# Attention's tail and the feed-forward start merged operation by operation, with reused memory written from the last scores on

## The chip, the cores and the metric

One core of a Trainium2 chip runs the whole program. The metric is the device time of one execution in microseconds (us). The engines are TensorE (PE), VectorE (DVE), ScalarE (ACT), GpSimd (POOL) and SyncE (SP, which here only issues DMAs).

## The reference

A decoder layer over x of 8 sequences of 256 tokens, 128 wide: causal self-attention with 16 heads of 8, cross-attention over a context of the same shape with 16 heads of 8, then a feed-forward part which is itself two layers of windowed attention (8 heads of 64, windows of 64, rotary turns, normalized q and k) and a gated hidden layer of 341.

```python
x = _layernorm(x + attn(x, Wq, bq, ...))                 # 16 heads, causal
x = _layernorm(x + xattn(x, ctx, ctx, Wq, bq, ...))      # 16 heads, over the context
# the feed-forward part, for l in range(2), on xl = x:
h = shift_token(xl)
q, k, v = split(h @ wqkv[l], 3)
q, k = rotary_xpos(l2norm(q) * q_scale[l], l2norm(k) * k_scale[l])
xl = xl + local_attention(q, k, v) @ wo[l]
h = layernorm(shift_token(xl)) * ln_g[l] + ln_b[l]
a, g = split(h @ w1[l] + b1[l], 2)
xl = xl + (a * gelu(g)) @ w2[l] + b2[l]
# and at the end
x = _layernorm(x + xl)
```

## The kernel before

**Two programs, one order per engine.** `attention_programs` and `ffn_programs` each give one `step(b)` function per engine, and each step is an order written out by hand: it calls operations such as `score_pair(b - 1, 4)` or `project(b, 0)`, each for one batch of 256 tokens, staggered by their lags. Attention counts M = 16 batches (8 of self-attention, then 8 of cross-attention), the feed-forward part V = 16 (8 per layer). Engines meet at semaphores only; each engine runs its instructions in the order in which they are written.

**What sets the order.** One loop per engine runs over s; in each turn it calls attention's `step(s)` and then the feed-forward `ffn_step(s - FFN_AT)`. With `FFN_AT = M + 3` the feed-forward step 0 comes behind attention's step 19, in which its last operations lie:

```python
M = 2 * B
FFN_AT = M + 3
END = FFN_AT + V + 9
for s in range(-3, END):
    step(s)
    ffn_step(s - FFN_AT)
```

**Attention.** `score_pair(m, u)` (lines 375 and 386 for the matmuls) makes the transposed scores of pair u of batch m and the plain scores of a later pair; DVE takes the maxima (L650), ACT the exponentials (`exps`, L568) out of one pair of PSUM banks, so that the next transposed scores wait for the last exponential. `values` (L442), `out_transposes` (L464), `normalize` (L681, L683), `context_transposes` (L471), `project_out` (L477), `residual` (L691), `statistics` (L697, L701), `roots` (L584, L586) and POOL's `normed` (L284) follow. The last `normed` makes the semaphore `x_normed` reach M; waiting for that is `over`:

```python
def over(eng):
    eng.wait_ge(x_normed, M)
```

**The feed-forward part.** For each batch: `in_transposes` (L1263), `high` (ACT, L1498) and `low` (DVE, L1672) split the input in two parts, `project` (t = 0, 1; L1269) makes q and k by six matmuls of 512 columns, `values_in` (L1269 too) v by three; `square` (L1505), `turn_cos` (L1684), `turn_sin` (L1692) and `sum_squares` (L1702) turn and measure q and k, `inverses` (L1514, L1517) gives inverse norms, POOL adds, caps and scales (`add_q` L1163, `add_k` L1170, `cap` L1178, `scale_q` and `scale_k` L1181). `turn_over` (L1302) transposes q and k, `scores` (L1318, L1328), `exps` (L1529), `prob_transposes` (L1341), `values` (L1354), `out_transposes` (L1364) and `project_out` (L1373) are the windowed attention; hidden norm, up-projections and down-projection come from step 5 on. `copy_values` is a pair of DMAs (L1097, L1099) of v to its place for the window behind, read by `values`.

**Memory.** The late tensors of the feed-forward part (`q_tok`, `k_tok`, `qT`, `kT`, `v_tok`, `v_back` and so on) lie in the memory of attention's tensors. Before their first write every engine waits for `over`. POOL clears some of them first (`clear`, L1154), and SP's `late_loads` brings in `wo`, `w2` and `w1` behind these clears, in feed-forward step 1. `split_later` spreads the splitting of weights in a high and a low part (lines 866, 870, 879, 883) over POOL's steps 0 to 3, and 5 and 6; `load_hidden(1)` fetches the second layer's `w1` in SP's step 4.

Of the kernel before, what the change touches and what calls it, by code (L numbers as in the profile page):

```python
# [160 lines left out]
def attention_programs(nc, sh, attn, weights, ctx):  # L161
# [104 lines left out]
    end.over, end.bank_free = over, bank_free  # L266

    def gpsimd(eng):
        def add_bias(m):
            st, n = m // B, m % B  # L270
            if st == 0:
                sh.wait_x(eng, n)
            else:
                eng.wait_ge(x_normed, n + 1)
            wait_bank(eng, emptied_of=[("wo", m - 2)])
            for t in range(NT):
                add = eng.tensor_tensor(x_res[:, m % 2, t, :], sh.x[:, n * NT + t, :], attn[st].bias[:, :],
                                        ALU.add)
# [41 lines left out]
        return step  # L320

    def tensor(eng):
# [202 lines left out]
        return step  # L525

    def scalar(eng):
# [104 lines left out]
        return step  # L632

    def vector(eng):
# [105 lines left out]
        return step  # L740
# [193 lines left out]
def ffn_programs(nc, sh, weights, memory, attn_memory, ctx_late, attn_end, out_d):  # L934
# [154 lines left out]
    def sync(eng):  # L1089
        def copy_values(v):  # L1090
# [4 lines left out]
            if v == 0:  # L1095
                eng.wait_ge(pool_set, CLEARS)
# [36 lines left out]
        return step, finish  # L1133

    def gpsimd(eng):
# [9 lines left out]
        def clear():  # L1145


            attn_end.over(eng)
            clears = [(v_tok[:, :, :, :, FD:FD + 1], 1.0), (kT[:, :, :, 2, :], 0.0), (v_back[64:128, :, 0, :, :], 0.0),
                      (hid[64:128, 2, :], 0.0),  # L1150
                      (weights.w2[0][64:128, 2, :], 0.0), (weights.w2[1][64:128, 2, :], 0.0)]
            for n, (where, value) in enumerate(clears):
                wait(eng, pool_set, n)
                eng.memset(where, value).then_inc(pool_set, 1)  # L1154
            eng.wait_ge(pool_set, len(clears))
            eng.memset(hid[96:97, 2, :], 1.0).then_inc(pool_set, 1)
            eng.wait_ge(pool_set, CLEARS)
# [63 lines left out]
        def step(b):  # L1221
            if b == -1:
                clear()
# [8 lines left out]
            weights.split_later(eng, 3 * (b - 0) + 0)  # L1232
# [8 lines left out]
            weights.split_later(eng, 3 * (b - 0) + 1)  # L1241
# [8 lines left out]
            weights.split_later(eng, 3 * (b - 0) + 2)  # L1250
        return step, clear_early

    def tensor(eng):
# [51 lines left out]
        def scores(v, g):  # L1305
# [4 lines left out]
            if v == 0 and g == 0:  # L1310
                attn_end.bank_free(eng, 2)
                eng.wait_ge(mask_set, 1)
                eng.wait_ge(pool_set, CLEARS)
# [165 lines left out]
        return step  # L1479

    def scalar(eng):
# [37 lines left out]
        def exps(v, g):  # L1519
# [4 lines left out]
            if v == 0 and g == 0:  # L1524
                attn_end.over(eng)
# [19 lines left out]
        def evac_turned(v, what, t):  # L1545
# [3 lines left out]
            if v == 0:  # L1549
                attn_end.over(eng)  # L1550
# [9 lines left out]
        def evac_values(v, t):  # L1560
# [3 lines left out]
            if v == 0:  # L1564
                attn_end.over(eng)
# [91 lines left out]
        return step  # L1657

    def vector(eng):
# [54 lines left out]
        def normalize(v, g):  # L1714
# [3 lines left out]
            if v == 0 and g == 0:  # L1718
                attn_end.over(eng)
# [140 lines left out]
        return step, set_mask  # L1860

    return sync, gpsimd, tensor, scalar, vector


def build(nc, args, out):
# [6 lines left out]
    with stack:  # L1872
# [31 lines left out]
        def attn_sb(name, shape, dt=F32):  # L1904
# [78 lines left out]
        FFN_AT = M + 3  # L1983
        END = FFN_AT + V + 9

        with nc.Block() as block:
            @block.sync
            def _(eng):
                step, finish = ffn_sync(eng)
# [9 lines left out]
                for s in range(-1 + FFN_AT, END):  # L1999
                    step(s - FFN_AT)  # L2000
# [3 lines left out]
            def _(eng):  # L2004
                step, (ffn_step, clear_early) = attn_gpsimd(eng), ffn_gpsimd(eng)
                clear_early()
                for s in range(-3, END):
                    step(s)
# [5 lines left out]
                    ffn_step(s - FFN_AT)  # L2014

            @block.tensor
            def _(eng):
                step, ffn_step = attn_tensor(eng), ffn_tensor(eng)
                for s in range(-3, END):
                    step(s)  # L2020
# [3 lines left out]
                    ffn_step(s - FFN_AT)  # L2024

            @block.scalar
            def _(eng):
                eng.preload_act_table_set("natural_log_exp_and_others")
                step, ffn_step = attn_scalar(eng), ffn_scalar(eng)
                for s in range(-3, END):  # L2030
                    step(s)
                    ffn_step(s - FFN_AT)

            @block.vector
            def _(eng):
                step, (ffn_step, set_mask) = attn_vector(eng), ffn_vector(eng)
# [72 lines left out]
```

## Time and profile before

| | us |
|---|---|
| median of 3 runs | 651.74 |
| lowest, highest | 651.58, 654.46 |
| the profiled execution | 650.03 |
| its span in the profile | 648.3 |
| PE, PE weight load busy | 592.0, 450.9 |
| DVE, ACT, POOL busy | 481.8, 479.7, 327.4 |

Busy times are sums over the span, and PE's weight loads run beside its matmuls. Times within the span count from its start; in them the attention part ends near 299 us and the feed-forward part begins there.

### The profile page before, as it was taken

What the parts mean: (1) busy time and instruction counts of PE and PEld (TensorE: products, weight loads), DVE (VectorE), ACT (ScalarE), POOL (GpSimd) and SP (SyncE); (2) the same over time, 40 slices, a digit from 0 to 9 for tenths busy, and PEclk for the clock granted to TensorE, in tenths of its full rate; (3) what the DMA queues carried; (4) which work ended last, traced back from release to release, by engine and by line L of the source; (5) the groups of instructions that cost most, each with busy time, mean ns of one, the idle gap of its engine ahead of it and who ended that gap; (6) DMA issues with size and microseconds to landing.
All of it is one profiled execution on the core that took longest, in us unless ns stands there. A gap on an engine that the chain in (4) does not pass through costs nothing.

```text
span 648.3 us, 18293 instructions
## 1 busy us (share of the span) xinstructions
PE 592.0 (91%) x6866; PEld 450.9 (70%) x6866; DVE 481.8 (74%) x966; ACT 479.7 (74%) x1033; POOL 327.4 (51%) x413
## 2 busy tenths in 40 slices
PE   2889999999999999874899999999999999999865
PEld 1556777776666666543678888887888888887754
DVE  2277777778988888844688887887878787877554
ACT  0357777777888888762588889799797997969552
POOL 4023444444222222116997698666766666766240
PEclk9989999999999999987799999999999999999998
DMA  2700000000000100002111111011111011111011
GB/s 77 219 1 3 3 1 3 3 1 3 2 2 1 51 2 2 2 1 65 37 27 37 46 31 31 5 28 31 30 31 23 11 30 31 30 31 31 6 38 32
DMA packets 22034, 16.81 MB, mean 26 GB/s; under 512 B 9098, under 2 KB 19132, under 8 KB 21948
## 3 DMA queue, kind: packets, MB, share of 16 engines
q1 hardware_dynamic: 21222, 15.31, 9.3%
q8 instruction: 56, 0.92, 0.6%
q10 hardware_dynamic: 726, 0.33, 0.2%
q14 instruction: 30, 0.25, 0.1%
HBM read 7.15 MB, written 1.05 MB: 13 GB/s over the span
## 4 chain that ended last, share of the span: by engine, by line
PE 81%; ACT 7%; issue 4%; DVE 4%; DMA 1%; POOL 0%; POOLq 0%; SPq 0%; DVEq 0%; ACTq 0%
PE banks L1269 11%; PE banks L442 8%; PE banks L386 6%; PE banks L356 6%; PE banks L1354 5%; PE banks L1341 5%; PE banks L1302 5%; PE banks L1391 5%; PE banks L1373 4%; PE banks L1328 4%; PE banks L397 3%; PE banks L1410 3%; PE banks L344 2%; PE banks L1318 2%; PE banks L464 2%
## 5 line engine op out<-in xcount | busy, mean ns | idle before, releaser
L650 DVE TENSOR_REDUCE attn_negmax<-banks 128x4 f32<-128x1024 f32 (+1 forms) x128 | 136.8, 1085 | 23.0 <-PE banks L397 18.3
L568 ACT ACTIVATE attn_probs<-banks 128x1024 f32<-128x1024 f32 (+1 forms) x128 | 117.5, 918 | 18.9 <-PE banks L386 15.2
L1269 PE MATMUL banks<-ffn_wqkvS,ffn_hT 128*128 128x512 f32 x288 | 83.1, 427 | 8.1 <-DVE ffn_by_sin L1692 4.9
L295 POOL TENSOR_SCALAR_AFFINE_SELECT attn_probs<-attn_probs 128x512 f32<-128x512 f32 x64 | 40.8, 638 | 92.5 <-ACT attn_probs L568 92.5
L284 POOL TENSOR_SCALAR x_all<-attn_y,attn_mv,attn_rstd 128x128 f32<-128x128 f32 x32 | 25.2, 798 | 103.3 <-ACT attn_rstd L586 90.5
L1529 ACT ACTIVATE ffn_probs<-banks,ffn_negmax 128x128 f32<-128x128 f32 x256 | 73.1, 376 | 2.2 <-DVE ffn_negmax L1710 2.0
L386 PE MATMUL banks<-attn_qm,attn_ks 32*128 32x256 f32 (+1 forms) x512 | 62.6, 321 | 5.3 <-ACT attn_probs L568 2.8
L1269 PEld LDWEIGHTS banks<-ffn_wqkvS,ffn_hT 128*128 128x128 f32 x288 | 53.6, 199 | 18.7 <-issue 4.8
L442 PE MATMUL banks<-attn_probs,va 128*32 128x256 f32 (+1 forms) x1024 | 62.5, 362 | 3.4 <-issue 2.9
L375 PE MATMUL banks<-attn_ks,attn_qs 32*128 32x256 f32 (+1 forms) x512 | 62.9, 323 | 0.3 <-ACT attn_qs L538 0.3
L386 PEld LDWEIGHTS banks<-attn_qm,attn_ks 32*128 32x128 f32 x512 | 38.7, 185 | 30.1 <-issue 13.8
L1163 POOL TENSOR_TENSOR ffn_q_sum<-ffn_by_cos,ffn_by_sin 128x512 f32<-128x512 f32 x32 | 40.9, 1277 | 26.3 <-DVE ffn_by_sin L1692 26.1
L1710 DVE TENSOR_REDUCE ffn_negmax<-banks 128x4 f32<-128x512 f32 x64 | 44.0, 688 | 12.5 <-PE banks L1328 12.4
L1536 ACT ACTIVATE ffn_probsT<-banks 128x512 f32<-128x512 f32 x48 | 28.7, 599 | 32.9 <-PE banks L1341 32.8
L442 PEld LDWEIGHTS banks<-attn_probs,va 128*32 128x32 f32 x1024 | 28.3, 109 | 24.5 <-issue 10.5
L1684 DVE TENSOR_TENSOR ffn_by_cos<-banks,ffn_rot 128x1024 f32<-128x1024 f32 x32 | 38.9, 1215 | 8.1 <-ACT ffn_squares L1505 8.1
L1170 POOL TENSOR_TENSOR ffn_k_sum<-ffn_by_cos,ffn_by_sin 128x512 f32<-128x512 f32 x32 | 41.0, 1282 | 6.5 <-DVE ffn_by_sin L1692 5.6
L356 PE MATMUL banks<-attn_hi,expander 128*128 128x256 f32 x128 | 39.1, 330 | 3.3 <-DVE attn_lo L640 1.8
L1391 PE MATMUL banks<-ffn_hn,ffn_w1S 128*128 128x512 f32 (+1 forms) x144 | 40.2, 423 | 1.0 <-issue 1.0
L1692 DVE TENSOR_TENSOR ffn_by_sin<-banks,ffn_rot 128x512 f32<-128x512 f32 x64 | 40.9, 679 | 0.0
L1354 PEld LDWEIGHTS banks<-ffn_v_back,ffn_probsT 128*64 128x64 f32 x512 | 32.3, 137 | 11.9 <-issue 10.5
L1341 PE MATMUL banks<-ident,ffn_probs 128*128 128x128 f32 x256 | 40.0, 279 | 0.0
(180 smaller groups left out, 1552.9 us busy)
## 6 DMA issues: line engine op xcount, KB each, us to landing
ffn_v_back<-ffn_v SPq DMA_DIRECT2D x16, 260.0 KB, 3.3
ffn_v_back<-ffn_v SPq DMA_DIRECT2D x16, 130.0 KB, 3.1
ffn_wqkv<-in_L_ffn_wqkv_dram SPq DMA_DIRECT2D x2, 768.0 KB, 5.3
out_dram<-x_all SPq DMA_DIRECT2D x4, 256.0 KB, 2.3
h<-h SPq DMA_DIRECT2D x16, 63.5 KB
ctx_all<-in_ctx_dram SPq DMA_DIRECT2D x1, 768.0 KB, 7.0
x_all<-in_x_dram SPq DMA_DIRECT2D x1, 512.0 KB, 4.6
ffn_wo<-in_L_ffn_wo_dram SPq DMA_DIRECT2D x2, 256.0 KB
```

Of the source, the lines that this page charges most:

```text
L356: mm = eng.matmul(at(use)[:, gi * T:gi * T + T], expander[:, w, e, at_g:at_g + 4, :].rearrange("p j c -> p (j c)"), part[:, w, :], start=( ...
L375: mm = eng.matmul(S[u % 2][jj][:, gi * T:gi * T + nk], qs[p:p + 32, m % 2, 2 * gp + gi, t * P:t * P + P], ks[p:p + 32, m % 2, 2 * gp + gi, ...
L386: mm = eng.matmul(TB[jj][:, gi * T + q0:gi * T + T], ks[p:p + 32, m % 2, 2 * gp + gi, t * P:t * P + P], qm[p:p + 32, m % 2, 2 * gp + gi, q ...
L442: mm = eng.matmul(at(use)[32 * c:32 * c + 32, q0:T], va[:, m % 2, t, 4 * (2 * gp + gi) + 2 * jp + jj, :], probs[:, 2 * p + t, jj, gi, q0:T ...
L568: eng.activation(probs[:, u, :, :, q0:T], sh.banks[1][:, :].rearrange("p (b a q) -> p b a q", b=2, a=2)[:, :, :, q0:T], ACT.Exp, scale=SM_ ...
L650: eng.tensor_reduce(negmax[:, m % 2, t, 8 * gp:8 * gp + 8] .rearrange("p (a c b) -> p c b a", c=2, b=2)[:, jp, :, :], sh.banks[2 * (u % 2) ...
L1269: mm = eng.matmul(out, hT[:, v % 2, f, t * P:t * P + P], weights.wqkvS[v // B][:, e, column:column + INNER], start=(i == 0), stop=(i == 2))
L1341: tr = eng.transpose(at(use)[:, k * P:k * P + P], probs[:, g % 2, k, :], sh.ident[:, :])
L1354: mm = eng.matmul(at(use)[64 * wl:64 * wl + 64, nth * (FD + 1):(nth + 1) * (FD + 1)], probsT[:, g % 2, k, 64 * wl:64 * wl + 64], (v_back, ...
L1391: mm = eng.matmul(at(use)[0:HIDS[j], :], weights.w1S[l][:, e, a:a + HIDS[j]], hn[:, q % 2, f, :], start=(i == 0), stop=(i == 2))
L1529: ex = eng.activation(probs[:, g % 2, 2 * hb + ii, :], S[hb][:, ii * P:ii * P + P], ACT.Exp, bias=negmax[:, g % 2, hb, ii:ii + 1])
L1710: eng.tensor_reduce(negmax[:, g % 2, :, :], sh.banks[1][:, :].rearrange("p (b h a k) -> p b h a k", b=2, h=2, a=2) [:, :, 0, :, :], AX.X, ...
```

## The change

Attention's last steps (15 to 19) and the feed-forward steps -1 to 2 are no longer two blocks: each of PE, ACT, DVE and POOL gets a function in which the same operations stand in one mixed order (`tensor_handover`, `scalar_handover`, `vector_handover`, `gpsimd_handover`). DVE's goes to its step 0 only. The `step` functions now return their operations by name for this. Behind the handover the feed-forward steps run as before.

A second wait, `scored`, stands beside `over`: all transposed scores have been made. Attention's tensors are allocated in another order, so that those that nobody reads after the last scores lie lowest, and the first feed-forward tensors lie on them; these wait for `scored`. POOL's clears are cut in two, three in `clear_first` (behind `scored`) and four in `clear_rest` (behind `over`, at the end of POOL's handover). SP issues `copy_values(0)`, then `late_loads`, and only then its steps; the splits of weights come three steps later, and so does SP's load of the second `w1`.

```diff
+    def scored(eng):
+        eng.wait_ge(st_done, 8 * M)
...
-            if b == 1:
-                late_loads()
-            elif b == 4:
+            if b == 7:
                 weights.load_hidden(eng, 1)
             if has(b - 3):
                 shift_mid(b - 3)
-            if has(b - 1):
+            if b - 1 > 0 and has(b - 1):
                 copy_values(b - 1)
...
+        def clear_first():
+            attn_end.scored(eng)
+            eng.memset(v_tok[:, :, :, :, FD:FD + 1], 1.0).then_inc(pool_set, 1)
+            eng.wait_ge(pool_set, 1)
+            eng.memset(kT[:, :, :, 2, :], 0.0).then_inc(pool_set, 1)
+            eng.wait_ge(pool_set, 2)
+            eng.memset(v_back[64:128, :, 0, :, :], 0.0).then_inc(pool_set, 1)
+            eng.wait_ge(pool_set, 3)
+        def clear_rest():
             attn_end.over(eng)
+            for n, where in enumerate((hid, weights.w2[0], weights.w2[1])):
+                eng.memset(where[:, 2, :], 0.0).then_inc(pool_set, 1)
+                eng.wait_ge(pool_set, 4 + n)
             eng.memset(hid[96:97, 2, :], 1.0).then_inc(pool_set, 1)
             eng.wait_ge(pool_set, CLEARS)
...
-            weights.split_later(eng, 3 * (b - 0) + 0)
+            weights.split_later(eng, 3 * (b - 3) + 0)
...
+def tensor_handover(a, f):
...
+    a.values(14, 3)
+    a.score_pair(15, 2)
+    f.in_transposes(0)
+    a.max_transposes(15, 1)
+    a.score_pair(15, 3)
+    a.score_pair(15, 4)
+    a.out_transposes(14, 1)
+    f.project(0, 0)
+    a.score_pair(15, 5)
+    a.values(15, 0)
+    a.context_transposes(14)
+    f.in_transposes(1)
+    f.values_in(0, 0)
+    a.score_pair(15, 6)
+    a.values(15, 1)
+    a.score_pair(15, 7)
+    a.out_transposes(15, 0)
+    f.project(0, 1)
+    a.project_out(14)
+    a.values(15, 2)
+    a.values(15, 3)
+    f.values_in(0, 1)
+    a.out_transposes(15, 1)
+    f.values_in(1, 0)
+    a.context_transposes(15)
+    f.project(1, 0)
+    f.in_transposes(2)
+    a.project_out(15)
+    f.turn_over(0, "q", 0)
+    f.turn_over(0, "k", 0)
+    f.scores(0, 0)
+    f.turn_over(0, "k", 1)
+    f.project(1, 1)
+    f.turn_over(0, "q", 1)
+    f.scores(0, 1)
...
+def scalar_handover(a, f):
...
+    a.exps(15, 2)
+    a.roots(13)
+    f.high(0)
+    a.exps(15, 3)
+    a.exps(15, 4)
+    f.square(0, 0)
+    a.exps(15, 5)
+    a.evac_out(15, 0)
+    a.evac_context(14)
+    a.exps(15, 6)
+    a.evac_out(15, 1)
+    f.high(1)
+    a.exps(15, 7)
+    f.inverses(0, 0)
+    f.square(0, 1)
+    a.evac_out(15, 2)
+    a.evac_out(15, 3)
+    a.roots(14)
+    f.evac_values(0, 0)
+    f.evac_values(0, 1)
+    f.inverses(0, 1)
+    a.evac_context(15)
+    f.square(1, 0)
+    f.high(2)
+    f.evac_turned(0, "q", 0)
+    a.roots(15)
+    f.evac_turned(0, "k", 0)
+    f.evac_values(1, 0)
+    f.inverses(1, 0)
+    f.exps(0, 0)
...
+def vector_handover(a, f):
...
+    a.less_maxima(15, 1)
+    f.low(0)
+    a.normalize(14, 1)
+    f.turn_cos(0, 0)
+    f.sum_squares(0, 0)
+    f.turn_sin(0, 0)
+    f.low(1)
+    a.normalize(15, 0)
+    a.residual(14)
+    a.statistics(14)
+    f.turn_cos(0, 1)
+    f.sum_squares(0, 1)
+    f.turn_sin(0, 1)
+    a.normalize(15, 1)
+    a.residual(15)
+    a.statistics(15)
...
+def gpsimd_handover(a, f):
...
+    f.add_q(0, 0)
+    f.add_k(0, 0)
+    f.cap(0, 0)
+    f.clear_first()
+    f.scale_q(0, 0)
+    f.scale_k(0, 0)
+    a.normed(14)
+    a.add_bias(15)
...
+    a.normed(15)
...
+    f.add_q(2, 0)
+    f.clear_rest()
...
-                for s in range(-1 + FFN_AT, END):
-                    step(s - FFN_AT)
+                copy_values(0)
+                late_loads()
+                for b in range(-1, END):
+                    step(b)
...
+                tensor_handover(a, f)
+                for b in range(3, END):
+                    f.step(b)
```

## Rows read from the trace of the kernel before

**Rows 1.** The page: busy us, share of the span and instructions of each engine.

```profile
PE 592.0 (91%) x6866; PEld 450.9 (70%) x6866; DVE 481.8 (74%) x966; ACT 479.7 (74%) x1033; POOL 327.4 (51%) x413
```

**Rows 2.** Stretches: length, busy us (x instructions) of each engine, TensorE clock, DMA share, GB/s.

```profile
280.00:285.00 5.00, 2.81 (x30) 1.66 (x31) 1.34 (x5) 3.33 (x6) 2.40 (x4) 0.97 0.01 3
285.00:290.00 5.00, 4.87 (x42) 2.20 (x34) 0.01 (x1) 3.45 (x6) 0.00 (x0) 0.68 0.00 0
...
295.00:300.00 5.00, 1.31 (x8) 0.89 (x8) 1.83 (x7) 1.53 (x5) 2.86 (x5) 0.84 0.00 0
300.00:305.00 5.00, 3.35 (x8) 2.27 (x8) 0.93 (x2) 1.66 (x3) 4.48 (x9) 0.50 0.34 97
...
315.00:320.00 5.00, 2.89 (x31) 1.97 (x29) 3.90 (x5) 3.12 (x8) 4.55 (x6) 0.89 0.16 42
320.00:325.00 5.00, 5.00 (x42) 3.74 (x40) 3.38 (x6) 3.70 (x11) 4.83 (x6) 0.77 0.01 2
...
340.00:360.00 20.00, 20.00 (x261) 16.52 (x260) 17.21 (x31) 17.32 (x47) 14.84 (x15) 1.00 0.17 42
380.00:400.00 20.00, 20.00 (x261) 16.60 (x260) 16.59 (x34) 17.76 (x46) 17.61 (x20) 1.00 0.12 26
```

**Rows 3.** Timeline of PE: start, us, engine, line, operation, count [idle before, releaser].

```profile
277.60 1.07 PE L442 MATMUL banks<-attn_probs,va 128*32 128x256 f32 x16
278.85 0.50 PE L386 MATMUL banks<-attn_qm,attn_ks 32*128 32x256 f32 x4 [0.17 <-ACT attn_probs L568]
...
280.53 0.50 PE L386 MATMUL banks<-attn_qm,attn_ks 32*128 32x256 f32 x4 [0.34 <-ACT attn_probs L568]
...
284.40 1.66 PE L442 MATMUL banks<-attn_probs,va 128*32 128x256 f32 x16
...
288.71 0.50 PE L386 MATMUL banks<-attn_qm,attn_ks 32*128 32x256 f32 x4
...
300.23 2.93 PE L1269 MATMUL banks<-ffn_wqkvS,ffn_hT 128*128 128x512 f32 x6 [3.22 <-DVE ffn_hT L1672]
...
313.37 1.63 PE L1269 MATMUL banks<-ffn_wqkvS,ffn_hT 128*128 128x512 f32 x6 [0.70 <-DVE ffn_by_sin L1692]
...
338.24 0.60 PE L1302 MATMUL banks<-ident,ffn_k_tok 128*128 128x128 f32 x4
...
344.10 0.27 PE L1354 MATMUL banks<-ffn_v_back,ffn_probsT 128*64 128x65 f32 x1
```

**Rows 4.** Timeline of ACT, same columns.

```profile
279.45 1.02 ACT L568 ACTIVATE attn_probs<-banks 128x1024 f32<-128x1024 f32 x1 [0.33 <-PE banks L386]
...
298.53 0.75 ACT L1498 ACTIVATE ffn_hT<-banks 64x256 fp32r<-64x256 f32 x2
303.19 1.02 ACT L1505 ACTIVATE ffn_squares<-banks 128x1024 f32<-128x1024 f32 x1 [3.91 <-PE banks L1269]
```

**Rows 5.** Timeline of DVE, same columns.

```profile
290.00 0.26 DVE L681 RECIPROCAL attn_rden<-banks 128x16 f32<-128x16 f32 x1 [5.99 <-PE banks L464]
...
304.25 1.23 DVE L1684 TENSOR_TENSOR ffn_by_cos<-banks,ffn_rot 128x1024 f32<-128x1024 f32 x1 [4.08 <-ACT ffn_squares L1505]
305.39 1.28 DVE L1692 TENSOR_TENSOR ffn_by_sin<-banks,ffn_rot 128x512 f32<-128x512 f32 x2
```

**Rows 6.** Timeline of POOL, same columns.

```profile
301.16 0.96 POOL L1154 MEMSET ffn_v_back<- 64x1040 f32 x1
...
315.35 1.18 POOL L870 TENSOR_SCALAR ffn_wqkvS<-ffn_wqkv 128x384 fp32r<-128x384 f32 x1
...
335.96 1.04 POOL L1181 TENSOR_TENSOR ffn_k_tok<-ffn_k_sum,ffn_inv 128x512 f32<-128x512 f32 x1
```

**Rows 7.** Timeline of SP, and DMA issues from 295 to 350 us: count, size, landing.

```profile
303.24 0.38 SPq L846 DMA_DIRECT2D ffn_w<-in_L_ffn_w_dram  x1
...
306.11 0.39 SPq L850 DMA_DIRECT2D ffn_wo<-in_L_ffn_wo_dram  x1
...
ffn_v_back<-ffn_v SPq DMA_DIRECT2D x2, 260.0 KB, 3.3
```

More of the change, by code:

```diff
@@ L318, in step @@
                 select(b - 1, 6)
-        return step
+        ops = Shared()
+        ops.step = step
+        ops.add_bias = add_bias
+        ops.normed = normed
+        ops.select = select
+        return ops
     def tensor(eng):
@@ L630, in step @@
                 evac_out(b - 1, 2)
-        return step
+        ops = Shared()
+        ops.step = step
+        ops.evac_context = evac_context
+        ops.evac_expanded = evac_expanded
+        ops.evac_out = evac_out
+        ops.evac_values = evac_values
+        ops.exps = exps
+        ops.roots = roots
+        return ops
     def vector(eng):
@@ L738, in step @@
                 maxima(b, 2)
-        return step
+        ops = Shared()
+        ops.step = step
+        ops.less_maxima = less_maxima
+        ops.low = low
+        ops.maxima = maxima
+        ops.normalize = normalize
+        ops.residual = residual
+        ops.spread_maxima = spread_maxima
+        ops.statistics = statistics
+        return ops
     return end, gpsimd, tensor, scalar, vector
@@ L1478, in step @@
                 turn_over(b - 1, "q", 1)
-        return step
+        ops = Shared()
+        ops.step = step
+        ops.in_transposes = in_transposes
+        ops.out_transposes = out_transposes
+        ops.prob_transposes = prob_transposes
+        ops.project = project
+        ops.scores = scores
+        ops.turn_over = turn_over
+        ops.values = values
+        ops.values_in = values_in
+        return ops
     def scalar(eng):
@@ L1656, in step @@
                 roots(b - 4)
-        return step
+        ops = Shared()
+        ops.step = step
+        ops.evac_T = evac_T
+        ops.evac_turned = evac_turned
+        ops.evac_values = evac_values
+        ops.exps = exps
+        ops.high = high
+        ops.inverses = inverses
+        ops.square = square
+        return ops
     def vector(eng):
@@ L1859, in step @@
                 low_hidden(b - 4)
-        return step, set_mask
-    return sync, gpsimd, tensor, scalar, vector
+        ops = Shared()
+        ops.step = step
+        ops.low = low
+        ops.sum_squares = sum_squares
+        ops.turn_cos = turn_cos
+        ops.turn_sin = turn_sin
+        ops.set_mask = set_mask
+        return ops
+    return sync, gpsimd, tensor, scalar, vector
+def tensor_handover(a, f):
+    a.values(13, 1)
+    a.max_transposes(14, 0)
+    a.score_pair(13, 7)
+    a.out_transposes(13, 0)
+    a.expand(15, "k", 0)
+    a.score_pair(14, 0)
+    a.project_out(12)
+    a.values(13, 2)
+    a.expand(15, "q", 0)
+    a.score_pair(14, 1)
+    a.values(13, 3)
+    a.score_pair(14, 2)
+    a.values_in(15)
+    a.max_transposes(14, 1)
+    a.score_pair(14, 3)
+    a.expand(15, "q", 1)
+    a.expand(15, "k", 1)
+    a.score_pair(14, 4)
+    a.out_transposes(13, 1)
+    a.score_pair(14, 5)
+    a.values(14, 0)
+    a.context_transposes(13)
+    a.score_pair(14, 6)
+    a.values(14, 1)
+    a.max_transposes(15, 0)
+    a.score_pair(14, 7)
+    a.out_transposes(14, 0)
+    a.score_pair(15, 0)
+    a.project_out(13)
+    a.values(14, 2)
+    a.score_pair(15, 1)
+    a.values(14, 3)
[33 more added lines that the diff above has]
+    f.scores(0, 1)
+    f.prob_transposes(0, 0)
+    f.turn_over(1, "q", 0)
+    f.values_in(1, 1)
+    f.scores(0, 2)
+    f.prob_transposes(0, 1)
+    f.turn_over(1, "k", 0)
+    f.project(2, 0)
+    f.values(0, 0)
+    f.values(0, 1)
+    f.scores(0, 3)
+    f.prob_transposes(0, 2)
+    f.out_transposes(0, 0)
+    f.scores(1, 0)
+    f.prob_transposes(0, 3)
+    f.in_transposes(3)
+    f.values(0, 2)
+    f.project(2, 1)
+    f.values(0, 3)
+    f.scores(1, 1)
+    f.turn_over(1, "q", 1)
@@ new lines, in gpsimd_handover @@
+def gpsimd_handover(a, f):
+    a.add_bias(12)
+    a.normed(12)
+    a.add_bias(13)
+    a.normed(13)
+    a.add_bias(14)
+    f.add_q(0, 0)
[6 more added lines that the diff above has]
+    a.add_bias(15)
+    f.add_k(0, 1)
+    f.cap(0, 1)
+    f.add_q(0, 1)
+    f.scale_k(0, 1)
+    f.scale_q(0, 1)
+    a.normed(15)
+    f.add_q(1, 0)
+    f.cap(1, 0)
+    f.add_k(1, 0)
+    f.scale_q(1, 0)
+    f.scale_k(1, 0)
+    f.add_k(1, 1)
+    f.add_q(1, 1)
+    f.cap(1, 1)
+    f.scale_q(1, 1)
+    f.add_q(2, 0)
+    f.clear_rest()
```

195 lines of the change are left out of this document (137 added, 58 removed).

## The prediction

> **What bounds the kernel now.** Read first the busy line of the page [rows 1]: TensorE (PE) is busy 592.0 of 648.3 us. The stretches [rows 2] show where it isn't: of every 5 us PE is busy 2.81 from 280, 4.87 from 285 (at a granted clock of 0.68), 1.31 from 295, 3.35 from 300 (clock 0.50) and 2.89 from 315 us. Behind the valley PE is full: 20.00 of 20 at 340 to 360 and again at 380 to 400, at clock 1.00. So a gain can come from that valley alone, and what shortens it is kept, since behind it PE sets the pace.
>
> Then the timelines, engine by engine. PE [rows 3]: the last steps of attention are a ring of two engines, four score matmuls, one exponential, and again: starts at 278.85 and 280.53, so 1.68 us, which is 0.50 of PE, 1.02 of ACT [rows 4] and two hand-overs of 0.08. The last scores start at 288.71 and end at 289.2. After them outputs, residual and statistics follow one another with little beside them. The first projection of the feed-forward part stands at 300.23, that of batch 1 (`project(1, 0)`) at 313.37, and the first instruction of its step 3, from which on PE's order is the same in both kernels (`turn_over(1, "k", 1)`), at 338.24. DVE had nothing to do for 5.99 us before 290.00 and for 4.08 before 304.25 [rows 5]. Of the 59.4 us from 278.85 to 338.24, PE's own work at 2.4 GHz is about 35 (an estimate, each operation of the list once by its fast length: 11 of attention, 24 of the feed-forward part, among it six projections of 1.4, that is the 1.63 at 313.37 without the overlap with its neighbour). 24 us is the most that merging can give.
>
> **The merge, followed.** Up to 278.85 nothing differs. I take each engine's new order and let an instruction start when its engine and its inputs are free, with durations of before.
>
> Attention's tail gets longer. PE: `in_transposes(0)` adds 0.4; it waits for the last maxima, as the max transposes behind it do anyway, so its wait costs nothing. ACT: `high(0)`, 0.75 [rows 4], stands ahead of `exps(15, 3)`, and the ring slips by 0.5. PE: `project(0, 0)`, at 283.8, stands ahead of the scores of pair 5, and `square(0, 0)`, 1.02 [rows 4], ahead of their exponential; values, transposes and a value projection stand ahead of pair 6. At full clock the last scores would end at 290.4. Now the clock: PE was granted 1.2 GHz from about 284.4 (sixteen value matmuls took 1.66 us, where they took 1.07 at 277.60 [rows 3]), after a stretch in which it was busy 2.81 of 5 [rows 2], and this stretch stays nearly as empty. A granted clock of 0.97 over 5 us and of 0.68 over the next 5 means 3.5 us at half speed. As they fall on `project(0, 0)`, I book 1.5: last scores end at 291.9, 2.7 later than now.
>
> From there to `project(1, 0)`: output transposes 0.6, `project(0, 1)` 1.4, `square(0, 1)` 1.02 with 0.3 behind the first inverse norms, DVE's `statistics(14)` in front 0.7, then `turn_cos` 1.23, `turn_sin` 1.28 [rows 5] and `sum_squares`, which reads as much as `turn_cos` and gets 1.2, with some overlap 3.6, `normalize(15, 1)` 0.6 queued behind them, `context_transposes(15)` 0.4. Sum 8.6: `project(1, 0)` starts at 300.5 instead of 313.37, 12.8 us earlier. The early memory matters here: the first writes into reused memory (`scale_q`, `evac_values`, near 296) wait for the last scores at 291.9, and no longer for the last normalization, which comes near 307 by this schedule. With the old wait the merge would give little.
>
> From `project(1, 0)` to step 3 before took 24.9 [rows 3], with a stretch at 1.2 GHz in it (0.89 and 0.77 from 315 to 325 [rows 2], 3.4 us). My schedule gives 25.5 at full clock, as `exps(0, 0)` now stands behind inverse norms, and batch 15's residual and roots are in the queues. Booked: +0.6; what a slow stretch would add to it is left inside the hand-overs below.
>
> **What else moves.** (1) POOL's splits: twelve pieces of at most 1.18 [rows 6] go from steps 0 to 3 to steps 3 to 6, four more from 5 and 6 to 8 and 9. Cost 0: 380 to 400 holds just such a mix of splits and hidden norm, with POOL at 17.61 of 20 and PE at 20.00 [rows 2]. That slack is their cover; without it a piece costs up to 1.18. They may give something too, as POOL is at 4.83 of 5 from 320 to 325 [rows 2]; taken as 0. The first users, up-projections in step 6 and layer 2's projections in step 8, come behind the last piece. (2) The clears: three go early, the longest 0.96 [rows 6], while POOL waits for the last scores. `scale_q(0, 0)`, `normed(14)` and `add_bias(15)` are queued behind them; `add_bias(15)` then ends near 301, and `residual(15)` wants it near 303. Cost 0, cover 2. `clear_rest` is four clears, 3.8 at most and 1.9 by their sizes; it stands ahead of `scale_k(1, 1)`, which now ends 1.2 before PE wants it (335.96 and 1.04 [rows 6] against 338.24): +0.4. (3) SP: `late_loads` stands ahead of all steps and waits for the clears of w2; `copy_values(1)` is queued behind it and its eight issues (303.24 to 306.50 [rows 7], 3.3 us). Clears end 1.3 before step 3 begins; loads 3.3, the copy's issues 0.8 and its landing 3.3 [rows 7] end 6.1 into the step, where `values(1, 0)` wants it 5.9 in (344.10 against 338.24 [rows 3]). As the loads are still landing then, I take +0.6, with bounds 0 and +4. (4) Tables, masks, and everything from step 4 on: same instructions, 0.
>
> The Trainium skill, "DMA: Bandwidth & Descriptors", section "Two DMAs through the same engine are not ordered", says that descriptors of one queue start in order. By it the copy's descriptors start only behind those of the loads; the sum would be +1.5 there instead of +0.6.
>
> (5) Hand-overs: I crossed engines some 25 times at 0.05; a present one in the ring costs 0.08 to 0.1 [rows 3, 4], so +1.3.
>
> **Sum.** 12.8 - 0.6 - 0.4 - 0.6 - 1.3 = 9.9 us saved. The profiled execution took 650.03 (span 648.3 and 1.7 around it), which gives 640.1. The median of the runs is 651.74, 1.7 above the profiled one, and from it the forecast is 641.8.
>
> **The rivals.** *Full clock.* PE at 2.4 GHz through the whole merged stretch: the 1.5 of the tail and the hand-overs' 1.3 come back, 12.7 saved, 639.0; with `values(1, 0)` not waiting, 638. For: projections fill the holes of 3 to 6 us. Against: the fall at 284.4 came behind a stretch at 2.81 of 5, and the merge changes it little. The Trainium skill, "TensorE: Matmul & The Clock Gate", Part 1, says that the clock halves after an idle time and comes back after sustained work; by that alone this rival's time would come out. The trace agrees at 295 to 305 (1.31 busy, then clock 0.50) and does not at 284.4, where no long idle time lies ahead of the fall.
>
> *Half the gain.* In-order queues of two programs wait for each other where my list has them free: ACT and DVE carry both streams, and an operation behind the wrong neighbour costs 1.0 to 1.3 [rows 4, 5]; four or five such pairs make 5: 4.9 saved, 646.8. 10 us more at 1.2 GHz would do the same.
>
> *Nothing.* The clock stays at 1.2 GHz for 20 us more of the merged 42, as it was from 300 on with PE busy 3.35 of 5 [rows 2]; that is 10 us of work time: 651.8. Against: my schedule has PE busy three quarters of it.
>
> *Slower, by POOL.* The moved splits lie on the path, because POOL, at 4.83 of 5 in the valley, sets the time of steps 3 to 9. It decides from 13.2 us exposed; sixteen at 1.18 are 18.9: 651.7 - 9.9 + 18.9 = 660.7. Against it: 340 to 360 and 380 to 400, POOL with 5.2 and 2.4 us to spare.
>
> **How the numbers follow.** Forecast 0.55, full clock 0.15, half the gain 0.17, nothing 0.08, slower 0.05. The range of 637.0 to 648.0 holds the first three, with the +4 of the copy in the forecast. 0.5% is 3.3 us, about what a measurement of this kernel can tell from no change: faster 0.87, same 0.08, slower 0.05.
>
> **What would show it.** Last scores near 291.9; `project(1, 0)` near 300.5; first instruction of step 3 (a k transpose) near 328; a clock below 1 twice, for 3 to 4 us each. A wait of `values(1, 0)` for the DMA of over 2 us, PE idle ahead of turned q or k in steps 5 and 6, or a ring slower than 2.5 us a pair would each show a step wrong. The prediction falls if the last scores come after 297, or if step 3 begins after 334.

## The result and the profile after

The changed kernel takes 637.88 us (median of 4 runs, 635.89 to 638.03); the kernel before, run beside it, 652.23 (4 runs). The ratio is 0.9767, with a 95% interval of 0.9736 to 0.9798: some 15 us faster (13 to 17). The prediction was 641.8 in a range of 637.0 to 648.0. The direction held, and the range held at its lower edge, by 0.9 us. The forecast value was 4 us too high, and the time lies near that of the full-clock rival (639.0).

The page of the changed kernel: span, busy line, clock line.

```profile
span 636.2 us, 18293 instructions
...
PE 587.4 (92%) x6866; PEld 447.4 (70%) x6866; DVE 481.6 (76%) x966; ACT 478.0 (75%) x1033; POOL 326.6 (51%) x413
...
PEclk9989999999999999999999999999999999999998
```

The clock line has no slice below 9 in the middle any more. The profiled execution took 637.98 (650.03 before). Stretches of it, columns as in [rows 2]:

```profile
280.00:285.00 5.00, 2.81 (x23) 2.06 (x24) 2.84 (x10) 3.87 (x9) 2.40 (x4) 1.00 0.02 3
285.00:290.00 5.00, 5.00 (x47) 3.09 (x49) 2.93 (x5) 3.38 (x6) 0.00 (x0) 1.00 0.00 0
...
295.00:300.00 5.00, 3.84 (x34) 2.34 (x23) 4.17 (x9) 2.71 (x9) 4.92 (x7) 1.00 0.21 40
300.00:305.00 5.00, 3.03 (x24) 2.29 (x26) 3.04 (x8) 3.60 (x9) 5.00 (x6) 1.00 0.16 45
...
315.00:320.00 5.00, 3.98 (x83) 3.00 (x81) 4.23 (x9) 3.65 (x11) 2.63 (x4) 1.00 0.00 2
320.00:325.00 5.00, 5.00 (x75) 3.94 (x71) 4.59 (x10) 4.19 (x11) 4.21 (x8) 1.00 0.14 39
...
340.00:360.00 20.00, 20.00 (x279) 16.91 (x276) 17.96 (x36) 17.79 (x48) 16.78 (x19) 1.00 0.20 47
360.00:380.00 20.00, 19.66 (x261) 16.30 (x260) 17.10 (x33) 16.95 (x45) 18.77 (x21) 1.00 0.12 26
380.00:400.00 20.00, 20.00 (x240) 16.32 (x240) 16.26 (x33) 18.33 (x42) 17.87 (x19) 1.00 0.17 43
```

PE is as empty as before in 280 to 285 (2.81 of 5, the same number), but the granted clock stays at 1.00, and 295 to 300 holds 3.84 where it held 1.31. From 340 on PE is full again, with one gap of 0.34 us between 360 and 380. The timeline of PE, columns as in [rows 3]:

```profile
280.15 0.50 PE L390 MATMUL banks<-attn_qm,attn_ks 32*128 32x256 f32 x4 [0.17 <-ACT attn_probs L582]
...
281.83 0.50 PE L390 MATMUL banks<-attn_qm,attn_ks 32*128 32x256 f32 x4 [0.33 <-ACT attn_probs L582]
...
284.89 1.64 PE L1311 MATMUL banks<-ffn_wqkvS,ffn_hT 128*128 128x512 f32 x6
...
290.86 0.50 PE L390 MATMUL banks<-attn_qm,attn_ks 32*128 32x256 f32 x4 [0.18 <-ACT attn_probs L582]
...
299.38 0.41 PE L475 MATMUL banks<-ident,attn_ctxn 128*128 128x128 f32 x2 [1.09 <-DVE attn_ctxn L705]
299.55 1.64 PE L1311 MATMUL banks<-ffn_wqkvS,ffn_hT 128*128 128x512 f32 x6
...
324.83 0.60 PE L1344 MATMUL banks<-ident,ffn_k_tok 128*128 128x128 f32 x4
...
331.57 0.24 PE L1396 MATMUL banks<-ffn_v_back,ffn_probsT 128*64 128x65 f32 x1 [0.81 <-DMA ffn_v_back<-ffn_v]
```

These lines are, in this order: the transposed scores of pair 2 and of pair 3 of batch 15, `project(0, 0)`, the last scores, `context_transposes(15)`, `project(1, 0)`, the first instruction of step 3, and `values(1, 0)`. L390 is L386 of before, L1311 is L1269, L1344 is L1302, L1396 is L1354. The 1.09 us ahead of `context_transposes(15)` is a wait for `normalize(15, 1)` on DVE (L705), which is where the forecast had the chain to `project(1, 0)` end.

Up to the scores of pair 2 all kernels here do the same work, but their start differs by up to 3 us from one execution to another (278.39 to 281.70 us). Part of this is TensorE's clock long before the handover: from 32 to 48 us its granted clock is 0.68 in the four profiles whose mark lies at 281.06 or later, and 0.89 in the nine others (278.39 to 280.23). So from here on I count from that mark. The marks stand at 278.85 before and at 280.15 in the changed kernel.

| us behind the scores of pair 2 | before | forecast | changed |
|---|---|---|---|
| last scores start | 9.86 | 12.5 | 10.71 |
| `project(0, 0)` | 21.38 | 4.95 | 4.74 |
| `project(1, 0)` | 34.52 | 21.65 | 19.40 |
| step 3 starts | 59.39 | 48.9 | 44.68 |
| `values(1, 0)` | 65.25 | 55.4 | 51.42 |

Step 3 starts 14.71 us earlier. 0.88 of it is given back ahead of `values(1, 0)`, so 13.83 remain there. The spans differ by 12.1: the mark itself stands 1.30 later in this execution, and about 0.4 more goes in the steps behind.

### The profile page after: what moved, and what is told of

The parts are those of the page before. It is cut to its first block and busy times, and to the rows that moved or that the text cites. A ratio compares the mean times of both kernels' runs of the same rounds, so it can differ in the third digit from the quotient of the medians.

```text
span 636.2 us, 18293 instructions
## 1 busy us (share of the span) xinstructions
PE 587.4 (92%) x6866; PEld 447.4 (70%) x6866; DVE 481.6 (76%) x966; ACT 478.0 (75%) x1033; POOL 326.6 (51%) x413
## 5 line engine op out<-in xcount | busy, mean ns | idle before, releaser
L1311 PE MATMUL banks<-ffn_wqkvS,ffn_hT 128*128 128x512 f32 x288 | 79.2, 409 | 0.1
L283 POOL TENSOR_SCALAR x_all<-attn_y,attn_mv,attn_rstd 128x128 f32<-128x128 f32 x32 | 25.2, 795 | 90.4 <-ACT attn_rstd L600 77.6
L390 PE MATMUL banks<-attn_qm,attn_ks 32*128 32x256 f32 (+1 forms) x512 | 62.4, 320 | 5.3 <-ACT attn_probs L582 2.8
L390 PEld LDWEIGHTS banks<-attn_qm,attn_ks 32*128 32x128 f32 x512 | 38.5, 184 | 30.3 <-issue 14.9
L1311 PEld LDWEIGHTS banks<-ffn_wqkvS,ffn_hT 128*128 128x128 f32 x288 | 50.4, 189 | 9.2 <-issue 0.4
L1396 PEld LDWEIGHTS banks<-ffn_v_back,ffn_probsT 128*64 128x64 f32 x512 | 32.3, 137 | 12.9 <-issue 11.5
L379 PEld LDWEIGHTS banks<-attn_ks,attn_qs 32*128 32x128 f32 x512 | 38.9, 187 | 2.3 <-issue 2.2
```

The lines of the kernel that those rows point to most:

```text
L379: mm = eng.matmul(S[u % 2][jj][:, gi * T:gi * T + nk], qs[p:p + 32, m % 2, 2 * gp + gi, t * P:t * P + P], ks[p:p + 32, m % 2, 2 * gp + gi, ...
L390: mm = eng.matmul(TB[jj][:, gi * T + q0:gi * T + T], ks[p:p + 32, m % 2, 2 * gp + gi, t * P:t * P + P], qm[p:p + 32, m % 2, 2 * gp + gi, q ...
L1311: mm = eng.matmul(out, hT[:, v % 2, f, t * P:t * P + P], weights.wqkvS[v // B][:, e, column:column + INNER], start=(i == 0), stop=(i == 2))
L1396: mm = eng.matmul(at(use)[64 * wl:64 * wl + 64, nth * (FD + 1):(nth + 1) * (FD + 1)], probsT[:, g % 2, k, 64 * wl:64 * wl + 64], (v_back, ...
```

## The experiments

**One part alone: the splits.** The kernel before with the splits three steps later (three such lines), and SP's load of the second `w1` with them.

```diff
-            elif b == 4:
+            elif b == 7:
                 weights.load_hidden(eng, 1)
...
-            weights.split_later(eng, 3 * (b - 0) + 0)
+            weights.split_later(eng, 3 * (b - 3) + 0)
...
```

> The kernel before with one part of the change alone: POOL's splits of weights and SP's load of the second w1 come three steps later, nothing is merged. Theory (the gain is the order and the early memory; where the splits stand costs and gives nothing): 651 to 652.5 us, ratio 0.999 to 1.001, and PE still full from step 3 on. Rival 1 (POOL, busy 4.83 of 5 us in the valley, was on the path there, and part of the gain is its relief): 2 to 4 us less, 648 to 650. Rival 2 (the splits hurt beside the hidden norm): 2 us or more above.

Measured: 651.91 (10 runs), ratio 1.0006 (0.9988 to 1.0025), no difference. PE's timeline, `project(1, 0)` and start of step 3:

```profile
314.56 1.63 PE L1269 MATMUL banks<-ffn_wqkvS,ffn_hT 128*128 128x512 f32 x6 [0.76 <-DVE ffn_by_sin L1692]
...
339.38 0.60 PE L1302 MATMUL banks<-ident,ffn_k_tok 128*128 128x128 f32 x4
```

The mark is at 280.04, so these are 34.52 and 59.34: the same as before to 0.05 us. POOL, though at 4.83 of 5 us, wasn't what the valley waited for, as long as the rest stood as it was.

**The clock alone.** The kernel before with idle matmuls on constant operands in PE's two holes ahead of `project(0, 0)` and `project(0, 1)`. The kernel that ran has 11 in the first and 6 in the second hole, not 11 in each as the expectation has it.

```diff
+            if v % B == 0 and t == 0:
+                weights.wait_projection(eng, v // B)
+            if N2 < 2:
+                attn_end.bank_free(eng, 2)
+                for i in range((11, 6)[N2]):
+                    eng.matmul(S[i % 2][:, :], weights.wqkvS[0][:, 0, 0:P], weights.wqkvS[0][:, 1, 0:INNER],
+                               start=True, stop=True)
...
-            if v % B == 0 and t == 0:
-                weights.wait_projection(eng, v // B)
```

> The kernel before with 11 idle matmuls of 512 columns (their result is never read) put on PE ahead of each of the first two projections, in its two holes of 3.2 us. Theory (the valley's low clock is a part of what the merge wins back): the granted clock from 300 to 310 rises from 0.50 to near 1, each projection takes 1.4 instead of 2.9 us, 3 to 4 us saved, 648 to 649. Rival (the clock costs nothing there as other engines set the time, or it doesn't rise): 651.5 to 653.

Measured: 652.43 (10 runs), ratio 1.0011 (0.9988 to 1.0033), no difference. The expectation of 3 to 4 us was wrong, but not because the clock stayed low. Stretches:

```profile
300.00:305.00 5.00, 4.22 (x19) 2.77 (x17) 1.48 (x3) 2.31 (x6) 4.49 (x9) 1.00 0.25 70
305.00:310.00 5.00, 2.98 (x12) 2.17 (x12) 4.01 (x7) 1.94 (x5) 4.74 (x6) 1.00 0.61 176
```

The clock is 1.00 where it was 0.50. PE's timeline: `project(0, 0)`, `project(1, 0)`, a k transpose of batch 0 and the start of step 3.

```profile
301.61 1.66 PE L1269 MATMUL banks<-ffn_wqkvS,ffn_hT 128*128 128x512 f32 x6 [0.66 <-DVE ffn_hT L1677]
...
312.21 1.63 PE L1269 MATMUL banks<-ffn_wqkvS,ffn_hT 128*128 128x512 f32 x6 [0.32 <-DVE ffn_by_sin L1697]
...
323.40 0.97 PE L1307 MATMUL banks<-ident,ffn_k_tok 128*128 128x128 f32 x4 [2.74 <-POOL ffn_k_tok L1181]
...
340.26 0.60 PE L1307 MATMUL banks<-ident,ffn_k_tok 128*128 128x128 f32 x4
```

`project(0, 0)` takes 1.66 instead of 2.93, and `project(1, 0)` comes 31.98 behind the mark (280.23) instead of 34.52. 2.5 us were won up to there. Then a k transpose waits 2.74 us for POOL's `scale_k`, and POOL has a piece of a split right ahead of that scaling:

```profile
321.26 0.99 POOL L866 TENSOR_TENSOR ffn_wqkvS<-ffn_wqkv,ffn_wqkvS 128x384 fp32r<-128x384 f32 x1
```

That transpose starts 43.17 behind the mark against 44.07 before, so 0.9 of the 2.5 us is left. Behind the wait the granted clock falls (0.85 and 0.80 from 320 to 330), the next projection takes 2.59 us instead of 1.64, and step 3 starts at 60.03. The gain is gone.

**Both together.** The two edits above in one kernel.

> The kernel before with both parts that gave nothing alone: 17 idle matmuls in PE's two holes (11 and 6, results never read) and the splits three steps later. Theory (two limits stand in parallel in the valley, the chain through PE at 1.2 GHz and POOL with its splits, so that removing one shows nothing and removing both shows): 2.5 to 4 us saved, 648 to 650, ratio 0.994 to 0.996. Rival (neither is a limit; a third chain sets the valley's time): 652 to 653, as each alone.

Measured: 648.64 (10 runs), ratio 0.9938 (0.9916 to 0.9960): 4.0 us faster, as expected, where each edit alone gave nothing. PE's timeline, same two instructions as for the first experiment:

```profile
313.69 2.04 PE L1269 MATMUL banks<-ffn_wqkvS,ffn_hT 128*128 128x512 f32 x6 [1.40 <-DVE ffn_by_sin L1697]
...
338.41 0.60 PE L1307 MATMUL banks<-ident,ffn_k_tok 128*128 128x128 f32 x4
```

With the mark at 281.70: 31.99 and 56.71. This time the 2.5 us stay (2.7 at step 3), and no k transpose waits for POOL. In the kernel before, two chains of nearly one length ran through the valley, one through PE at 1.2 GHz and one through POOL with its splits.

**The old wait in the merged order.** `scored` waits for the last normalization again; what would block is moved behind it.

```diff
     def scored(eng):
-        eng.wait_ge(st_done, 8 * M)
+        eng.wait_ge(x_normed, M)
...
-    f.values_in(1, 0)
     a.context_transposes(15)
     f.project(1, 0)
+    a.project_out(15)
     f.in_transposes(2)
-    a.project_out(15)
+    f.values_in(1, 0)
...
-    f.evac_values(0, 0)
-    f.evac_values(0, 1)
     f.inverses(0, 1)
     a.evac_context(15)
     f.square(1, 0)
+    a.roots(15)
+    f.evac_values(0, 0)
+    f.evac_values(0, 1)
     f.high(2)
     f.evac_turned(0, "q", 0)
-    a.roots(15)
...
+    a.normed(14)
+    a.add_bias(15)
+    a.normed(15)
     f.clear_first()
     f.scale_q(0, 0)
     f.scale_k(0, 0)
-    a.normed(14)
-    a.add_bias(15)
...
-    a.normed(15)
```

> The changed kernel with the old wait: what reuses attention's memory waits for the last normalization again, and the operations that would then block each other (first clears, first scalings, value evacuations, the third input transposes) stand behind it. Theory (the early memory is needed for about half of the gain): the first turned q comes 5 to 7 us later, 643 to 645 us. Rival (the merged order alone is the gain, as other chains hide the wait): 638 to 639.5.

Measured: 646.82 (10 runs), ratio 0.9919 (0.9889 to 0.9949), 5.3 us faster than before and above the 643 to 645 expected. PE's timeline: input transposes of batch 2, the first turned q, step 3; and ACT's value evacuation.

```profile
308.65 0.69 PE L1305 MATMUL banks<-ident,x_all 128*128 128x128 f32 x2 [4.74 <-ACT ffn_v L1618]
...
310.51 1.09 PE L1344 MATMUL banks<-ident,ffn_q_tok 128*128 128x128 f32 x4
...
334.56 0.60 PE L1344 MATMUL banks<-ident,ffn_k_tok 128*128 128x128 f32 x4
```

```profile
307.51 1.08 ACT L1618 ACTIVATE ffn_v<-banks 128x512 f32<-128x512 f32 x2 [1.76 <-POOL x_all L283]
```

The input transposes wait 4.74 us for a value evacuation, which itself waits for the last normalization (POOL L283). From the mark (279.38) step 3 comes at 55.18: 4.2 earlier than before and 10.5 later than in the changed kernel, of which some 1.5 stood there already at `project(1, 0)` (20.93) by a stretch at 1.2 GHz. So the early memory, with the order that it allows, carries roughly two thirds of the gain (15.2 us against 5.3 by the ratios). The figure holds what the clock loses as well: 0.50 to 0.77 was granted from 300 to 320 in this execution. "The merge would give little" without it was too strong: it gives 5.3 us.

**A merge of the first three operations only.** In each of the four lists all feed-forward operations but three stand behind attention's last.

```diff
     a.score_pair(15, 2)
     f.in_transposes(0)
     a.max_transposes(15, 1)
     a.score_pair(15, 3)
     a.score_pair(15, 4)
     a.out_transposes(14, 1)
-    f.project(0, 0)
     a.score_pair(15, 5)
...
     a.project_out(15)
+    f.project(0, 0)
+    f.in_transposes(1)
+    f.values_in(0, 0)
+    f.project(0, 1)
```

> The changed kernel with a merge of the first three operations alone: in_transposes(0), high(0) and low(0) stay in attention's tail, all others of the feed-forward part stand behind attention's last on each engine. Theory (the gain grows with all of the overlap; this takes only the 3.2 us hole ahead of the first projection): 3 to 5 us saved, 647 to 649. Rival (most of the gain is that first hole and the clock that falls behind it): 8 us or more saved, under 644.

Measured: 654.37 (8 runs), ratio 1.0028 (1.0005 to 1.0051), slower than before by 1.8 us. Both theories were wrong here. PE's timeline: `project(0, 0)`, then `project(0, 1)` with values, and `project(1, 0)`.

```profile
303.08 1.62 PE L1311 MATMUL banks<-ffn_wqkvS,ffn_hT 128*128 128x512 f32 x6
...
309.80 3.56 PE L1311 MATMUL banks<-ffn_wqkvS,ffn_hT 128*128 128x512 f32 x9 [4.17 <-DVE ffn_by_sin L1753]
...
316.86 2.49 PE L1311 MATMUL banks<-ffn_wqkvS,ffn_hT 128*128 128x512 f32 x6 [2.09 <-DVE ffn_by_sin L1753]
```

The hole of 3.22 us ahead of the first projection is gone, and yet `project(0, 0)` stands 22.02 behind the mark (281.06) against 21.38: attention's tail is longer, by `high(0)` in the ring and by 1.2 GHz from 285 to 300 in this execution. Behind it PE waits 4.17 us for `turn_sin`, where it waited 3.23 in the kernel before. DVE's merged list has `sum_squares` ahead of `turn_sin`; before, it stood behind:

```profile
307.24 1.21 DVE L1763 TENSOR_REDUCE ffn_ssq<-ffn_squares 128x16 f32<-128x1024 f32 x1
308.37 1.28 DVE L1753 TENSOR_TENSOR ffn_by_sin<-banks,ffn_rot 128x512 f32<-128x512 f32 x2
```

By these starts it puts `turn_sin` off by 1.1 us, and it does so twice ahead of `project(1, 0)`: 2.3 us, an estimate. In the full merge PE has other work there. How much of the loss is the clock and how much the order this run doesn't separate.

**The splits at their old place in the merged kernel.** Nine pieces in POOL's list, the rest three steps earlier, and SP's load of the second `w1` at step 4 again.

```diff
     a.normed(15)
+    f.over()
     f.add_q(1, 0)
     f.cap(1, 0)
     f.add_k(1, 0)
     f.scale_q(1, 0)
+    f.split(0)
     f.scale_k(1, 0)
+    f.split(1)
+    f.split(2)
     f.add_k(1, 1)
+    f.split(3)
...
-            weights.split_later(eng, 3 * (b - 3) + 0)
+            weights.split_later(eng, 3 * (b - 0) + 0)
```

> The changed kernel with the splits of weights at their old place: nine pieces within POOL's part of the merged stretch, as soon as the last normalization allows, the others three steps earlier than in the changed kernel; SP's load of the second w1 at step 4 again. Theory (POOL was a second limit in the valley: with its holes filled by other work it limits again, so that moving the splits is a needed half of the change, though alone it gave nothing): 9.8 us of pieces against 5.2 us of POOL's idle time between 305 and 323, 3 to 6 us above the changed kernel. Rival (POOL has slack enough, the splits may stand anywhere): within 0.5 us of it.

Measured: 641.38 (4 runs), ratio 0.9834 (0.9812 to 0.9856); the changed kernel beside it 637.99 (6 runs), 0.9783 (0.9753 to 0.9812). That is 3.4 us slower; the two intervals just touch. The stretch in which it happens, PE's timeline there, and POOL's:

```profile
325.00:330.00 5.00, 0.92 (x5) 0.95 (x6) 1.27 (x2) 0.59 (x1) 4.58 (x9) 0.69 0.17 51
```

```profile
329.08 1.09 PE L1346 MATMUL banks<-ident,ffn_k_tok 128*128 128x128 f32 x4 [4.13 <-POOL ffn_k_tok L1215]
```

```profile
326.18 0.53 POOL L1188 MEMSET ffn_hid<- 128x512 f32 x1
...
327.89 1.04 POOL L1215 TENSOR_TENSOR ffn_k_tok<-ffn_k_sum,ffn_inv 128x512 f32<-128x512 f32 x1
```

PE waits 4.13 us for `scale_k(1, 1)` and is busy 0.92 of 5. `clear_rest` and that scaling come at the end of a POOL that has no hole left. Step 3 starts 48.99 behind the mark (280.09) instead of 44.68; up to 40 us behind the mark both profiles run at full clock and agree within 0.03 us.

**The same kernel again.**

> The changed kernel itself once more, as the mark for the runs beside it: ratio to before 0.975 to 0.979.

Measured: 637.99 (6 runs, 635.74 to 642.62), ratio 0.9783 (0.9753 to 0.9812). Its profiled execution is the most useful of all, because the stretch at 1.2 GHz comes in it. Stretches and PE's timeline, with the instructions of the changed kernel's table:

```profile
280.00:285.00 5.00, 2.96 (x19) 2.32 (x18) 2.06 (x7) 3.90 (x7) 2.40 (x4) 0.80 0.02 3
285.00:290.00 5.00, 5.00 (x28) 2.60 (x26) 1.86 (x4) 2.05 (x3) 0.00 (x0) 0.52 0.00 0
```

```profile
279.31 0.50 PE L390 MATMUL banks<-attn_qm,attn_ks 32*128 32x256 f32 x4 [0.17 <-ACT attn_probs L582]
...
284.69 2.91 PE L1311 MATMUL banks<-ffn_wqkvS,ffn_hT 128*128 128x512 f32 x6
...
292.95 0.50 PE L390 MATMUL banks<-attn_qm,attn_ks 32*128 32x256 f32 x4 [0.18 <-ACT attn_probs L582]
...
301.64 1.64 PE L1311 MATMUL banks<-ffn_wqkvS,ffn_hT 128*128 128x512 f32 x6
...
327.50 0.60 PE L1344 MATMUL banks<-ident,ffn_k_tok 128*128 128x128 f32 x4
```

`project(0, 0)` takes 2.91 us instead of 1.64. From the mark (279.31): last scores 13.64, `project(1, 0)` 22.33, step 3 48.19. The instructions and their order are the same, and only the clock differs: 2.93 us by the last scores, 2.93 by `project(1, 0)` and, with a second stretch of 0.69 from 305 to 310, 3.51 by step 3. One of the six runs, 642.62, lies well above the rest.

**The copy and the clears.** First `copy_values(1)` ahead of the late loads, then `clear_rest` ahead of `add_q(2, 0)` as well.

```diff
-            if b - 1 > 0 and has(b - 1):
+            if b - 1 > 1 and has(b - 1):
                 copy_values(b - 1)
...
                 copy_values(0)
+                copy_values(1)
                 late_loads()
...
     f.scale_q(1, 1)
-    f.add_q(2, 0)
     f.clear_rest()
+    f.add_q(2, 0)
```

> The changed kernel with copy_values(1) issued ahead of the late loads. Theory (values(1, 0) waits 0.8 us for that copy because it is queued behind eight loads, and PE alone sets the pace from there): the wait goes and the time falls by 0.8 us against the changed kernel. Rival (the wait only moves to the next operation, or the hole is filled later): no difference, within 0.2 us.

> As the run before, and clear_rest ahead of add_q(2, 0) instead of behind it, in POOL's hole of 2.7 us. Theory (the clears are ahead of scale_k(1, 1), but PE doesn't wait for it at 324.8): as the run before, within 0.3 us. Rival (my term of 0.4 us for these clears is real): 0.4 less than the run before.

Measured: 637.51 (5 runs), ratio 0.9766 (0.9741 to 0.9790), and 636.57 (4 runs), 0.9758 (0.9738 to 0.9778); the changed kernel beside them 637.99 and 0.9783. The intervals overlap, so no gain is shown in the time. In the trace the wait is gone: from the start of step 3 to `values(1, 0)` it is 5.86 us (323.07 to 328.93) in the second kernel, as before the change, and 6.74 in the changed kernel. The 0.9 us is there in the trace; it is small beside the 3 us by which the clock makes executions differ, and one more profile of the changed kernel has the wait at 0.16 us only. The moved clears change nothing in the start of step 3: 44.68 behind the mark with and without. The second of this copy's two DMAs in SP's queue, first in the changed kernel and then in the second kernel here:

```profile
326.63 0.60 SPq L1130 DMA_DIRECT2D ffn_v_back<-ffn_v  x1
```

```profile
311.87 0.60 SPq L1130 DMA_DIRECT2D ffn_v_back<-ffn_v  x1
```

The edit moves the issue itself, from 46.48 to 33.48 behind the mark, so by 13 us: in the changed kernel it stands behind the eight loads, and those start only at 322.75, when POOL has cleared `w2`. From issue to landing this DMA takes 4.8 us in the changed kernel. In two more profiles with the same eight loads ahead it takes 4.2 and 3.7, with the copy first 3.6 and 3.7, and in the kernel before, where no load is near, 4.6. So the late issue is shown; that the loads also hold up the copy once it is issued is not.

**A filled ring.** The last kernel with six idle matmuls ahead of the scores of pair 4.

```diff
     a.score_pair(15, 3)
+    f.idle_matmuls(6)
     a.score_pair(15, 4)
```

> The changed kernel with the copy and the clears moved (as in e4_copy_clear) and six idle matmuls of 512 columns (1.3 us, results never read) in PE's hole of 1.7 us ahead of the scores of pair 4. Theory (the stretch at 1.2 GHz behind that hole comes in some executions and not in others, and costs 2.9 us when it comes; a filled hole keeps the clock up): project(0, 0) takes 1.64 us in the profile, and the runs lie 1 to 2 us below e4_again, with less spread. Rival (the fall is set by something else): the same times and spread as e4_again.

> e4_copy_clear once more as the mark for e9_fill_ring: ratio to before 0.974 to 0.978; if its profile shows project(0, 0) at 2.9 us, the last scores stand 13.6 us behind the scores of pair 2, otherwise 10.7.

Measured: 637.40 (5 runs, 635.55 to 638.75), ratio 0.9776 (0.9755 to 0.9798), against 637.45 (6 runs, 635.54 to 639.70), 0.9774 (0.9750 to 0.9799). No difference in the median. PE's timeline of the filled kernel: the idle matmuls and `project(0, 0)`.

```profile
282.19 1.66 PE L1527 MATMUL banks<-ffn_wqkvS 128*128 128x512 f32 x6
...
284.82 1.64 PE L1311 MATMUL banks<-ffn_wqkvS,ffn_hT 128*128 128x512 f32 x6
```

The filled kernel has `project(0, 0)` at 1.64 in its one profile, its mark kernel at 2.18 (last scores 12.22 behind the mark). One profile each doesn't show that the fill holds the clock, and the times don't either. That stays open.

## Why the prediction came out as it did

- **Where the gain lies, and that it stays.** Held. It is in the valley; PE sets the pace behind it, in both kernels. The chain to `project(1, 0)` ends in `normalize(15, 1)` on DVE, as forecast.
- **Attention's tail gets longer.** Held in kind: 0.85 us instead of 2.7. 1.5 of the difference is the term for the clock. It failed in both ways: in the profiled execution the fall didn't come, and where it comes it costs 1.5 to 2.9 at the last scores, once to twice what I booked. It comes in some executions of one and the same kernel: of the seven profiles of kernels with the full merge and the early wait (the filled ring among them), four have `project(0, 0)` at 1.64 (last scores at 10.70 to 10.72), the others at 2.18 and 2.91 (12.22 to 13.64). The forecast's sign, a clock below 1 twice, is what the second profile of the changed kernel shows and the first doesn't. To book a fixed 1.5 for something that comes or doesn't was the first step that failed.
- **The schedule by hand.** At full clock it had the last scores at 11.1, `project(1, 0)` at 20.2, step 3 at 46.1 with the clears' 0.4. Measured at full clock: 10.71, 19.40, 44.68. It was too long, not too short. The 1.3 for hand-overs stood on top of that and had nothing to stand for. This is the second step that failed: with 0.05 us per crossing the schedule was already 0.4 to 1.4 us too long. That most crossings have work queued on both sides may be why; no run separates it.
- **The 24.9 us from `project(1, 0)` to step 3.** +0.6 booked, 25.28 measured, +0.4.
- **The clears.** Booked +0.4, measured 0: `scale_k(1, 1)` ends before PE asks, and moving the clears changed nothing.
- **The copy.** Booked +0.6 and measured 0.88 against before. The bound of +4 was far off. The landing of 3.3 in the sum is that of the first of the copy's two DMAs; the second is issued 0.5 later and took 4.6 already in the kernel before, against 4.8 in the changed kernel. The Trainium skill, "DMA: Bandwidth & Descriptors", section "Two DMAs through the same engine are not ordered", says that descriptors of one queue start in order. I had +1.5 by it, and these runs neither show it nor rule it out: the wait vanishes when the copy goes first, but that moves its issue by 13 us too.
- **The splits.** "Cost 0" for their new place held. What I had as "may give something, taken as 0" is the finding: alone they give 0, with the merge they are worth 3.4 us. POOL's 4.83 of 5 us in [rows 2] did mean a limit, though a second one beside the first.
- **The old wait.** I had written that the merge would give little with it: 5.3 us, so that term was undersized.
- **The rivals.** Full clock came nearest, both in time and by the clock line of this profile; in three of the seven its condition fails. Half the gain and nothing: no. Slower by POOL: no, PE is full from step 3 on but for the copy's 0.81 us and the 0.34 named above, with 100.00 of 100 us at 400 to 500.

The sum of 9.9 against a measured 13.8 at `values(1, 0)`: 1.5 of clock, 0.7 of the schedule ahead of `project(1, 0)`, 1.3 of hand-overs, 0.4 of clears and 0.2 behind it make 4.1, less 0.3 that the copy cost more: 3.8 of the 3.9 between the two, the rest being rounding. Of these 3.9 the 1.5 is luck of the profiled execution: in another one of the same kernel the fall came.

## What to carry to other kernels

Where a valley between two programs is bound by a chain, merging their orders operation by operation can be forecast by a patient schedule (here, at full clock, 46.1 us to step 3 against 44.68 measured), and the memory that the second program reuses decides how early its chain can start. Treat a resource near 5 of 5 us as a possible second limit even when removing it shows nothing: in this kernel two limits of one length had to be moved together, as the ratios 1.0006, 1.0011 and 0.9938 show. A term that depends on the clock of TensorE is no fixed addition but two cases, each with its own time.

## What was not expected of the hardware

The fall of the granted clock to 1.2 GHz is not fixed by the kernel. With the same instructions, and PE busy 2.81 and 2.96 of 5 us from 280 to 285, one execution kept 1.00 from 285 to 290 and another had 0.52, a difference of 2.9 us at the last scores. Far ahead of the handover, from 32 to 48 us, it was granted 0.89 or 0.68 with the same work, and the four profiles with 0.68 reach the mark latest. The page "TensorE: Matmul & The Clock Gate" of the Trainium skill says in its Part 1 that the point of the change to the fast clock depends on where the first matmul falls, and that it varies from run to run. That it varies these profiles show; what sets it no run here shows.
